# Patch embedding of a vision tower: the norm's gain and bias go into the copies of the turned patches, the row constants come first, and weight sums move into attention

**Profiler page.** One profiled execution on the slowest core, in us unless ns is written; L12 is line 12 of the kernel. 1 busy time (PEld: TensorE's weight loads), 2 busy tenths in 40 slices (PEclk: granted clock), 3 DMA queues, 4 the chain that ended last, 5 costly groups with the idle time before them and its releaser, 6 DMA issues.

```text
span 352.7 us, 8036 instructions
## 1 busy us (share of the span) xinstructions
PE 328.0 (93%) x3057; PEld 281.7 (80%) x3057; DVE 195.6 (55%) x567; ACT 130.6 (37%) x299; POOL 80.6 (23%) x119
## 2 busy tenths in 40 slices
PE   7999989899899999997789998899999999999994
PEld 6876866678698899895576776667999999998993
DVE  6878488888651343317765889688322423222234
ACT  2532655674633344431445773152211112211120
POOL 1323186630241010024235410111300000000050
PEclk9999899999899999999899998585999999999999
DMA  7930116998976922343960003940367889148713
GB/s 261 315 134 0 52 35 212 329 424 329 423 291 208 365 108 68 129 196 101 401 288 2 2 0 121 427 168 13 116 213 299 305 350 346 73 158 292 327 60 99
DMA packets 20788, 70.89 MB, mean 201 GB/s; under 512 B 4402, under 2 KB 13188, under 8 KB 15764
## 3 DMA queue, kind: packets, MB, share of 16 engines
q1 hardware_dynamic: 19028, 65.75, 50.4%
q0 software_dynamic: 1728, 4.72, 3.8%
HBM read 61.56 MB, written 7.69 MB: 196 GB/s over the span
## 4 chain that ended last, share of the span: by engine, by line
PE 58%; DVE 20%; DMA 11%; issue 4%; POOL 2%; ACT 2%; SPq 1%; DVEq 1%; POOLq 0%
PE psum L1229 18%; PE psum L1238 13%; PE psum L649 5%; PE psum L518 4%; DMA xw<-slots_in 3%; DVE srec L846 3%; DMA arena<-w 3%; DVE smax L836 2%; PE psum L587 2%; DVE sc L840 2%; PE psum L643 2%; PE psum L1208 2%; DMA arena<-xp 2%; PE psum L1574 2%; DMA slots_in<-xd_z,slot_i 1%
## 5 line engine op out<-in xcount | busy, mean ns | idle before, releaser
L1229 PEld LDWEIGHTS psum<-xwT,arena 128*128 128x128 f32 x736 | 84.3, 192 | 1.5 <-issue 0.9
L1229 PE MATMUL psum<-xwT,arena 128*128 128x128 f32 x736 | 84.7, 275 | 0.5 <-DMA arena<-w 0.5
L1238 PE MATMUL psum<-arena,prob 128*128 128x256 f32 x272 | 61.5, 379 | 0.0
L1238 PEld LDWEIGHTS psum<-arena,prob 128*128 128x128 f32 x272 | 50.4, 190 | 6.1
L1378 ACT ACTIVATE act_a<-psum 128x128 f32<-128x128 f32 x72 | 20.0, 277 | 82.5 <-PE psum L1229 81.9
L1300 DVE TENSOR_TENSOR prob<-psum,act_a 128x128 f32<-128x128 f32 x72 | 21.0, 292 | 44.2 <-ACT act_a L1378 44.2
L1123 POOL DMA_DIRECT2D slots_out<-zw x15 | 8.4, 557 | 125.8 <-DVE zw L1311 81.0
L1371 ACT ACTIVATE prob<-psum,par_s 128x128 f32<-128x128 f32 x64 | 23.5, 367 | 36.5 <-PE psum L1229 32.0
L587 PE MATMUL psum<-causal_b,identb 128*128 128x296 bf16 x156 | 30.9, 348 | 2.2 <-DMA xd_z<-slots_out,slot_gi 1.2
L587 PEld LDWEIGHTS psum<-causal_b,identb 128*128 128x128 bf16 x156 | 16.6, 117 | 10.8 <-DMA xd_z<-slots_out,slot_gi 1.6
L886 POOL TENSOR_TENSOR arena<-arena,cst 128x296 f32<-128x296 f32 x32 | 21.7, 698 | 0.0
(11 more groups left out here) (237 smaller groups left out, 520.0 us busy)
## 6 DMA issues: line engine op xcount, KB each, us to landing
arena<-w SPq DMA_DIRECT2D x28, 1024.0 KB, 10.5
arena<-w SPq DMA_DIRECT2D x10, 2048.0 KB, 8.5
arena<-xp SPq DMA_DIRECT2D x5, 384.0 KB, 6.4
slots_out<-zw POOLq DMA_DIRECT2D x15, 128.0 KB, 6.2
xw<-slots_in SPq DMA_DIRECT2D x15, 128.0 KB, 4.0
slots_in<-zero SPq DMA_DIRECT2D x1, 1792.0 KB, 7.1
slots_out<-zero SPq DMA_DIRECT2D x1, 1792.0 KB, 12.9
arena<-arena SPq DMA_DIRECT2D x16, 74.0 KB, 1.9
```

The source lines that it names most:

```text
L1229: last = nc.tensor.matmul(bank(1 + f % 4)[:, part * WIN:(part + 1) * WIN], w1v[:, k, part * FF + f * P:part * FF + (f + 1) * P], rows[:, k ...
L1238: last = nc.tensor.matmul(bank(into)[:, 0:D], hid[:, f, :], w2v[:, f, :], start=(f == 0), stop=(f == FC - 1))
```

**Timings so far.**

| what | value |
| --- | --- |
| time, median of 3 runs | 355.61 us (354.87 to 356.59) |
| profiled execution | 354.41 us, span 352.7 us, granted clock 0.955 |
| busy share of the span | PE 93%, DVE 55%, ACT 37%, POOL 23% |
| PE busy from 12.0 to 32.5 us | 20.50 of 20.50 us, DVE 17.06, ACT 6.75 |
| PE busy from 32.5 to 42.0 us | 8.82 of 9.50 us, granted clock 0.82 |
| PE busy from 42.0 to 56.0 us | 13.06 of 14.00 us, DVE 10.91, ACT 8.81 |
| DMA share from 56.0 to 95.0 us | 0.95, 358 GB/s |

**Task.**

```python
# x: (16, 3, 96, 96); 36 patches of 768 values per image, 256 channels out
y = _layernorm(patches, ln1_g, ln1_b)          # over 768
y = jnp.einsum('bnd,de->bne', y, Wp) + bp
y = _layernorm(y, ln2_g, ln2_b)                # over 256
# a cls token is put ahead of each image: 37 rows, 16 images
# layer 0: x + attention(layernorm(x)) with rotary embedding and causal mask, then 8 experts by centroid
# layer 1: attention with ternary weights scaled by mean(|w|), 8-bit rows, then 8 routed experts
```

**Patch.** ScalarE's copies of the turned patches now apply gain and bias (six copies per tile, with ln1 as scale and bias), and Wp is used as it is; the product of the norm's bias with Wp is gone. The row constants of all five tiles are computed ahead of the first turn, into banks of their own, from small loads on the queues of ScalarE and GpSimd. TensorE turns the next tile between the two halves of a product. ScalarE measures the fifth tile's patch norm and normalizes the first three tiles' rows for attention; VectorE makes their shift. Three constants and the four sums of absolute weights go from the end of the embedding to the last four copies of turned values, the products with ones (bank 7 instead of bank 5) to behind the early scores, with 4 instead of 10 matmuls that keep the clock warm, and the scales made from them to behind attention's loop. Not shown: the loads, the rename of a semaphore count, and the move of one constant table.

```diff
@@ -360,12 +369,15 @@
                 nc.scalar.activation(dst[:, i, :], h[:, i, :], ACT.Identity, bias=shift_both[:, kind, i:i + 1],
                                      scale=rstd_both[:, kind, i:i + 1]).then_inc(s("rows_normed"), 1)
 
-        EMBED_STAGES = [("patch", 0), ("patch", 1), ("patch_norm", 0), ("patch", 2), ("patch_norm", 1), ("patch", 3), ("patch_norm", 2),
-                        ("patch", 4), ("patch_norm", 3), ("bias", 0), ("y", 0), ("patch_norm", 4), ("y", 1), ("h", 0), ("y", 2), ("x", 0),
-                        ("h", 1), ("y", 3), ("x", 1), ("h", 2), ("y", 4), ("x", 2), ("h", 3), ("h", 4), ("x", 3), ("weights", 0), ("x", 4)]
+        EMBED_STAGES = [("patch", 0), ("patch", 1), ("patch_norm", 0), ("patch_norm", 1), ("patch", 2), ("patch", 3), ("patch_norm", 2), ("y", 0),
+                        ("patch_norm", 3), ("h", 0), ("y", 1), ("shift", 0), ("patch_norm", 4), ("h", 1), ("y", 2), ("shift", 1), ("h", 2),
+                        ("y", 3), ("shift", 2), ("h", 3), ("y", 4), ("h", 4), ("x", 3), ("x", 4)]
+        EMBED_POWERS = [("patch", 0), ("patch", 1), ("patch", 2), ("patch", 3), ("y", 0), ("h", 0), ("patch", 4), ("y", 1), ("h", 1), ("y", 2),
+                        ("h", 2), ("y", 3), ("h", 3), ("y", 4), ("h", 4)]
         POWERS_OF = {"patch": 0, "y": 1, "h": 2}
         NORMS = 3 * TILES
-        EMBED_POWERS = [stage for stage in EMBED_STAGES if stage[0] in POWERS_OF]
+        NORMS_VECTOR = 3 * TILES - 1
+        EMBED_ON_SCALAR = 3
 
         def embed_vector(dve, do):
             nc.vector.memset(zero[:], 0.0).then_inc(s("zeros"), 1)
...
@@ -401,33 +413,34 @@
                     statistics("patch", i, patches[:, i, :], groups=3)
                 elif stage == "patch_norm":
                     power_done("patch", i)
-                    nc.vector.tensor_scalar(patches[:, i, :], patches[:, i, :], mean_of("patch", i), rstd_of("patch", i),
+                    if i == TILES - 1:
+                        dve.wait_ge(s("patch_sum"), 2)
+                        mean = patch_mean[:, 0:1]
+                    else:
+                        mean = mean_of("patch", i)
+                    nc.vector.tensor_scalar(patches[:, i, :], patches[:, i, :], mean, rstd_of("patch", i),
                                             ALU.subtract, ALU.mult).then_inc(s("patch_normed"), 1)
-                elif stage == "bias":
-                    dve.wait_ge(s("in_rows"), 48)
-                    dve.wait_ge(s("bias_ps"), 1)
-                    nc.vector.tensor_tensor(bp_s[:], psum[:, 7, 0:D], bp_s[:], ALU.add).then_inc(s("bias_row"), 1)
-                    dve.wait_ge(s("bias_row"), 1)
-                elif stage == "weights":
-                    weight_means_vector(dve)
                 elif stage == "y":
+                    if i == 0:
+                        dve.wait_ge(s("in_bias"), 32)
                     dve.wait_ge(s("y_ps"), i + 1)
-                    nc.vector.tensor_tensor(x[:, i, :], psum[:, 4 + i % 2, 0:D], bp_s[:], ALU.add).then_inc(s("y_read"), 1)
+                    nc.vector.tensor_tensor(x[:, i, :], y_bank(i), bp_s[:], ALU.add).then_inc(s("y_read"), 1)
                     dve.wait_ge(s("y_read"), i + 1)
                     statistics("y", i, x[:, i, :])
                 elif stage == "h":
-                    if i == 0:
-                        dve.wait_ge(s("in_const"), 32)
                     power_done("y", i)
                     do(nc.vector.tensor_tensor(rstd_of("y", i), rstd_of("y", i), table("is_patch")[:, i:i + 1], ALU.mult))
                     do(nc.vector.scalar_tensor_tensor(out=centred(i), in0=x[:, i, :], scalar=mean_of("y", i), in1=ln2g_s[:],
                                                       op0=ALU.subtract, op1=ALU.mult))
-                    dve.wait_ge(s("cls_ps"), i + 1)
                     statistics("h", i, h[:, i, :])
+                elif stage == "shift":
+                    power_done("h", i)
+                    nc.vector.scalar_tensor_tensor(out=shift3[:, i:i + 1], in0=rstd_of("h", i), scalar=-1.0, in1=mean_of("h", i),
+                                                   op0=ALU.mult, op1=ALU.mult).then_inc(s("shift3_ready"), 1)
                 else:
                     power_done("h", i)
                     nc.vector.tensor_scalar(x[:, i, :], h[:, i, :], mean_of("h", i), rstd_of("h", i),
...
@@ -450,9 +465,16 @@
 
         def embed_gpsimd(pool):
             pool.wait_ge(s("in_first"), 16)
-            for n, (kind, i) in enumerate(EMBED_POWERS):
+            measured = 0
+            for kind, i in EMBED_POWERS:
                 k = POWERS_OF[kind]
-                pool.wait_ge(s("veps_ready"), n + 1)
+                if (kind, i) == ("patch", TILES - 1):
+                    pool.wait_ge(s("patch_var"), 1)
+                    nc.gpsimd.tensor_scalar(veps3[:, k, i:i + 1], patch_var[:], EPS, None, ALU.add).then_inc(s("pool_own"), 1)
+                    pool.wait_ge(s("pool_own"), 1)
+                else:
+                    measured += 1
+                    pool.wait_ge(s("veps_ready"), measured)
                 nc.gpsimd.tensor_tensor(rstd3[:, k, i:i + 1], veps3[:, k, i:i + 1], table("minus_half")[:, 0:1],
                                         ALU.pow).then_inc(s("rstd_ready"), 1)
 
...
@@ -460,36 +482,66 @@
             b = 2 * (c % 2)
             return psum[:, b:b + 2, :].rearrange("p b n -> p (b n)")[:, 0:ROWS]
 
-        def patch_banks(i):
-            b = 2 * (i % 2)
-            return psum[:, b:b + 2, :].rearrange("p b n -> p (b n)")[:, 0:PD]
+        def row_bank(i):
+            return psum[:, 5 + (i + 1) // 2, (i + 1) % 2 * D:(i + 1) % 2 * D + D]
 
         def tile_bank(i):
             return psum[:, i, 0:D]
 
+        def y_bank(i):
+            return psum[:, i % 2, 0:D]
+        TURN = PC // 2
+        def turned_part(i, c):
+            g = (i * PC + c) // TURN
+            return psum[:, 2 + g % 3, c % TURN * P:(c % TURN + 1) * P]
         def embed_scalar(act, do):
-            act.wait_ge(s("in_embed"), 32)
-            for c in range(PC):
-                nc.scalar.activation(wpg_s[:, c, :], wp_s[:, c, :], ACT.Copy, scale=ln1_s[:, 0, c:c + 1]).then_inc(s("wpg_ready"), 1)
-            for i in range(TILES):
-                act.wait_ge(s("patchT_ps"), i + 1)
-                nc.scalar.activation(patchT[:, :, i * P:(i + 1) * P], patch_banks(i).rearrange("p (c n) -> p c n", n=P),
-                                     ACT.Copy).then_inc(s("patchT"), 1)
-                if i == 0:
-                    act.wait_ge(s("in_first"), 16)
-                    nc.scalar.activation(identb[:], ident, ACT.Copy)
+            junk = prob[:].rearrange("p b n k -> p (b n k)")[:, 0:PD]
+            def gain_turned(i):
+                for c in range(PC):
+                    if c % TURN == 0:
+                        act.wait_ge(s("patchT_ps"), (i * PC + c) // TURN + 1)
+                    nc.scalar.activation(patchT[:, i, c, :], turned_part(i, c), ACT.Identity, bias=ln1_s[:, 1, c:c + 1],
+                                         scale=ln1_s[:, 0, c:c + 1]).then_inc(s("patchT"), 1)
+            def measure(i):
+                act.wait_ge(s(f"in_patch{i}"), 16)
+                do(nc.scalar.activation(junk, patches[:, i, :], ACT.Copy, accum_out=patch_sum[:]))
+                nc.scalar.activation(patch_mean[:, 0:1], patch_sum[:], ACT.Copy, scale=1.0 / PD).then_inc(s("patch_sum"), 1)
+                nc.scalar.activation(patch_mean[:, 1:2], patch_sum[:], ACT.Copy, scale=-float(PD) ** -1.5).then_inc(s("patch_sum"), 1)
+                act.wait_ge(s("patch_sum"), 2)
+                nc.scalar.activation(junk, patches[:, i, :], ACT.Square, bias=patch_mean[:, 1:2], scale=float(PD) ** -0.5,
+                                     accum_out=patch_var[:]).then_inc(s("patch_var"), 1)
+            act.wait_ge(s("in_gains"), 16)
+            gain_turned(0)
+            act.wait_ge(s("in_first"), 16)
+            nc.scalar.activation(identb[:], ident, ACT.Copy)
+            gain_turned(1)
+            measure(TILES - 1)
+            for i in range(2, TILES):
+                gain_turned(i)
+            for i in range(EMBED_ON_SCALAR):
+                act.wait_ge(s("shift3_ready"), i + 1)
+                nc.scalar.activation(x[:, i, :], h[:, i, :], ACT.Identity, bias=shift3[:, i:i + 1],
+                                     scale=rstd3[:, POWERS_OF["h"], i:i + 1]).then_inc(s("x_scaled"), 1)
+        def constants_scalar(act):
             act.wait_ge(s("in_const"), 32)
             nc.scalar.activation(earlier_b[:], table("earlier"), ACT.Copy)
             nc.scalar.activation(ones_b[:], table("ones"), ACT.Copy)
             nc.scalar.activation(causal_b[:], table("causal"), ACT.Copy).then_inc(s("identb_ready"), 1)
-            quant_weights_scalar(act)
 
         def turned_bank(i):
-            return i if i < 3 else 10 - i
+            return 2 + i if i < 3 else 10 - i
 
...
@@ -500,59 +552,43 @@
```

(167 more changed lines are left out.)

3 lines of the change are left out of this document (1 added, 2 removed).

**Effect.** Change in run time: +2.1%.

The changed kernel takes 365.48 us (360.87 to 367.63, 4 runs) beside 355.24 us for the kernel before (353.81 to 356.59, 4 runs): the ratio is 1.021, 95% interval 1.0126 to 1.0295. The ratios in this document compare fast runs alone, and two of the changed kernel's four runs (367.28 and 367.63 us) were slow ones, so this ratio is lower than that of the two medians. No change, 355.5 us, had been forecast, with a range of 352.5 to 358.0; the measured time lies outside.

A forecast was written before the change was run, and what follows sets the result against it. VectorE was to bound the embedding, with the projection 3.4 us sooner; 1.4 us kept at the scores, then -1.4 + 0.2 + 1.9 = +0.7 us, with about 1 us perhaps regained in the experts: 355.5 us, range 352.5 to 358.0.

The forecast's parts named there:

- What limits the embedding: Embedding: TensorE alone would be done some 5 us earlier, but VectorE becomes the limit, as unit 0 also waits for the fifth y.
- The sum: Embedding: VectorE's statistics, norms, four tiles of 3.4 us, GpSimd waits and last read, added from 9.63: about 30 us.
- When that chain starts: Embedding: VectorE's chain counted from the third tile's statistics at 9.63, so the first projection starts near 30.3, 3.4 us sooner.
- The wait for the weight sums: Attention loop: first scores wait for VectorE's wraw copy behind its second rotation; VectorE waits 1.1 us, then about 0.8 us.
- The strongest way to the other side: Attention loop: VectorE has slack behind wraw, so the embedding's 3.4 us stay: 352.2 us; chance of faster 0.33.
- The weight sums between the copies of turned values: Attention: ScalarE's constants and four sums, 0.74 us each, delay the copies; first scores gain only about 1.4 of 3.4 us.
- What was to come back in the experts: First expert stage: weight transfers start about 1 us sooner and may take as much off it.
- a gain of 3.4 us in the embedding: Embedding: the first attention projection starts near 30.3 instead of 33.73, 3.4 us sooner.
- a loss of 2.1 us in the loop: Start of attention's loop: 0.2 us plus 1.9 us of VectorE's waits for scores and the next output.

**Why the prediction was wrong.**

The main cause of the outcome is two waits of the change's own making: attention's loop waits for the copy of the weight sums (4.4 us), and the embedding's first product comes so late that the first projection starts 3.4 us later than before. With the copy of the weight sums put ahead of VectorE's second rotation, and with the start repaired (two broadcast loads behind the patches again, an early activation that loads ScalarE's table, the row constants behind the first product and all 16 warming matmuls ahead of the first turn), the kernel takes 354.36 us, ratio 1.0008 (0.995 to 1.0066) to the kernel before. With the copy moved alone it takes 358.31 us, ratio 1.0116; with the start repaired alone 359.83 us, ratio 1.0143.

- **What limits the embedding: right.** It was said that VectorE would become the limit, and that the first projection would wait for the fifth y. In the changed kernel the projection follows that read at once, and from the first y, VectorE's read of the first tile's product (20.16), to the end of the fifth (37.05) it is 16.9 us. The sum had its first y at 9.63 + 3.06 for two tiles' statistics + 0.67 for a norm = 13.36, and the fifth read done at about 30 (its terms add up to 29.75), so 16.4 to 16.6 us. Inside this stretch it allowed two waits for GpSimd of 0.5 us; there were four, 1.88 us together, and VectorE's own work was some 0.4 us shorter.
- **When that chain starts: the step that failed.** The sum laid VectorE's instructions end to end from 9.63 us and let the first y wait for nothing, which put the projection at 30.3. It starts at 37.15. The third tile's statistics came at 11.67, 2.04 us late, and then VectorE waited 4.92 us for the first product: the first y came at 20.16 instead of 13.36, 6.80 us late, and the whole miss is 6.85. Three things stand behind it. Undone together, they gave a first y at 15.03 us in one run and 14.51 in another; of the three, only the effect of the loads on the patches was tested alone, and the rest is read from the traces.
  - Two broadcast rows, loaded first on GpSimd's queue, held up the second tile's patches: 8.41 us, and 7.88 in another run with them; 6.09 with only these two loads moved back, 5.90 to 6.59 in three more runs with them moved back, 5.95 before. With them moved back alone the first product still came late, as the row constants held TensorE until 9.63. The Trainium skill, DMA: Bandwidth & Descriptors, section "Issuing engines are not separate DMA queues", says that transfers started from SyncE, ScalarE or GpSimd share the same 16 DMA engines and interleave; the trace agrees, with the patches, loaded by SyncE, 1.3 to 2.5 us later beside the loads on GpSimd's queue.
  - ScalarE's table load, 1.28 us, stood at 0.84 us before, under the loads. In the changed kernel the first activation comes behind two waits, one for the gains and one for TensorE's turn, and the load with it, at 11.64, on the chain that ends last. A wait alone doesn't hold the load: before, the first activation stood behind a single one, until 8.31. With a small activation put first, the load ran at 1.71. The Trainium skill, ScalarE: Activation LUTs, section "What ACT_TABLE_LOAD costs", gives 1283 ns for the load; the trace's 1.28 us agrees.
  - TensorE ran at the lower of its two clock levels (1.2 of 2.4 GHz). The first product's matmuls took 653 ns, the later ones 379. The granted clock reads 1.00 in that stretch, but the run in which only the copy of the weight sums was moved, with the same start, has 656 ns for the same matmuls where it reads 0.50. Before, 16 full-width warming matmuls stood ahead of the first turn, with 0.57 us between; in the changed kernel 8, then ten matmuls of two rows, then 1.04 us of idle time. Which of these kept the clock low no run separates.
- **The wait for the weight sums: right in kind, half its size.** It was said that VectorE would lose 1.1 us for scores, 0.8 us for the next output and 0.2 us for the copy, 2.1 in all. It lost 4.4: it waited 2.50 and 1.60 us beside the copy's 0.17, as TensorE came out of an idle time of 4.37 us and took 0.72 us for eight score matmuls (0.44 with the copy earlier) and 1.93 us for the turned probabilities (1.07). The granted clock there, from 65 to 70 us, is 0.50. The matmuls between the copy and the end of the scores took 2.07 us; the same groups took 1.14 us one pair of images later, and 1.1 us is what had been forecast for them, so the forecast fits the higher clock level. The strongest way to the other side, that VectorE has slack behind this copy, fell with the same waits.
- **The weight sums between the copies of turned values: right in kind, too high.** 2.0 us were forecast to be given back between the projection and the first scores. These did wait for the last copy, but came 17.84 us behind the projection instead of 16.93, so 0.91 us were lost. (A sum had been read as 0.74 us; the starts at 25.90 and 26.66 give 0.76.)
- **What was to come back in the experts: not seen.** The weight transfers were to start about 1 us sooner; the first is issued at 63.67 instead of 58.67, as attention came later, and behind the fifth smax the changed kernel is 0.38 us slower.

The forecast of no change rested on a gain of 3.4 us in the embedding that was a loss of 3.4, and on a loss of 2.1 us in the loop that was 4.4. The gain did not come back in full with the repairs either: with both of them the first projection starts at 33.15, 0.58 us sooner than before, and with the row constants also spread in small groups at 31.99, 1.74 us sooner.

**What to carry to other kernels.**

When work is moved off a busy engine, follow the first item through the new pipeline, with its first transfer, first table load and first matmul, before the steady pace is priced; here the pace was nearly right and the start 7 us late. A small bookkeeping copy that another engine waits for belongs ahead of a long stretch of its own engine's work: one line moved took 4.3 us out of the loop. And where TensorE is left idle for long, here 4.37 us, the matmuls behind it may run at the lower clock and belong in the price of the wait.

**What the runs showed of the hardware.**

Ten matmuls that use only two rows, in one block of 2.42 us, were followed by a fall of the granted clock to 0.56 in one run and 0.62 in another, with TensorE busy for 2.00 of every 2.00 us; with the same matmuls in groups of two to four between full-width products, in one execution, it stayed at 1.00 and the turns at 0.82 instead of 1.49 us. Whether the rows or something else of the block makes it fall, no run here separates.

The same 24 matmuls of the first projection took 6.22 us where the granted clock was 1.00 from 30 to 40 us, 7.91 in the kernel before (0.90, then 0.76) and 8.92 in a run with 0.50 from 35 to 40 us. A difference of 1 or 2 us between two traces can lie there and not in the edit.

The granted clock of a stretch read 1.00 from the start of the changed kernel although its first product's matmuls took 653 ns instead of 379; there the matmuls' own durations are the better witness.
